# A two-layer tower on one core: expert weights stationary, loaded for each tile, and a rebuilt polynomial attention

**Trace summary.** The page is one execution under the profiler, slowest core; times in us unless marked ns, Lnnn a source line. Parts: engine busy times, 40 slices in busy tenths (PEclk is TensorE's granted clock), DMA queues, the critical chain, the costliest instruction groups (busy, mean ns, idle before and its releaser), DMA issues. The chain is left out here.

```text
span 1502.0 us, 18445 instructions
## 1 busy us (share of the span) xinstructions
PE 1289.3 (86%) x5444; PEld 637.4 (42%) x5445; DVE 736.0 (49%) x1345; ACT 577.4 (38%) x1076; POOL 259.3 (17%) x256
## 2 busy tenths in 40 slices
PE   0768999998999997699946879943999999999996
PEld 0431233232323253455523334521666666666664
DVE  6538777877887236256648796273111111111111
ACT  0330667676767742033313875010222222222221
POOL 7001100000000003713342000003222222222211
PEclk9985999999999998899977999966999999999998
DMA  3282830333030040222240000025111122111661
GB/s 101 73 201 105 192 44 3 44 44 45 3 43 2 1 152 15 105 71 81 83 154 9 1 0 1 22 90 191 19 29 22 22 60 74 22 23 27 227 232 14
DMA packets 53330, 99.40 MB, mean 66 GB/s; under 512 B 7918, under 2 KB 37806, under 8 KB 50960
## 3 DMA queue, kind: packets, MB, share of 16 engines
q1 hardware_dynamic: 41600, 77.24, 18.2%
q0 software_dynamic: 11664, 21.32, 6.2%
HBM read 68.26 MB, written 31.20 MB: 66 GB/s over the span
## 5 line engine op out<-in xcount | busy, mean ns | idle before, releaser
L534 DVE TENSOR_REDUCE NM<-banks 128x1 f32<-128x1024 f32 x256 | 301.2, 1218 | 83.1 <-PE banks L579 83.0
L512 ACT ACTIVATE arena<-banks 128x512 f32<-128x512 f32 x512 | 269.1, 601 | 113.1 <-PE banks L612 113.0
L1441 PE MATMUL banks<-arena 128*128 x624 | 276.1, 595 | 0.0
L1381 DVE TENSOR_TENSOR arena<-arena,banks 128x1024 f32<-128x1024 f32 x39 | 47.6, 1221 | 323.1 <-ACT arena L1329 323.1
L579 PE MATMUL banks<-arena 96*128 96x512 bf16 x512 | 173.1, 414 | 16.3 <-PEq L214 13.1
L1465 PE MATMUL banks<-arena 128*128 x780 | 182.3, 381 | 2.1 <-DVE arena L1396 0.8
L1441 PEld LDWEIGHTS banks<-arena 128*128 128x128 f32 x624 | 116.2, 191 | 131.9 <-issue 131.9
L612 PE MATMUL banks<-arena 99*128 99x512 bf16 x512 | 153.4, 386 | 11.1 <-DVE NM L534 9.2
L1465 PEld LDWEIGHTS banks<-arena 128*128 128x128 f32 x780 | 145.0, 190 | 39.3 <-issue 23.2
L621 PE MATMUL banks<-arena 128*32 128x512 f32 x1024 | 147.9, 612 | 0.0
L1329 ACT ACTIVATE arena<-banks 128x512 f32<-128x512 f32 x78 | 42.3, 595 | 245.2 <-PE banks L1441 245.2
(11 more groups left out here) (206 smaller groups left out, 1308.6 us busy)
## 6 DMA issues: line engine op xcount, KB each, us to landing
arena<-in_gu SPq DMA_DIRECT2D x8, 2048.0 KB, 8.5
arena<-qk_parts SPq DMA_DIRECT2D x96, 128.0 KB, 6.3
arena<-in_dn SPq DMA_DIRECT2D x8, 1024.0 KB, 11.0
qk_parts<-arena SPq DMA_DIRECT2D x16, 384.0 KB, 2.5
rows<-const SPq DMA_DIRECT2D x1, 5304.0 KB, 23.4
arena<-rows SPq DMA_DIRECT2D x39, 136.0 KB, 2.1
arena<-in_w SPq DMA_DIRECT2D x1, 4608.0 KB, 14.2
arena<-parts SPq DMA_DIRECT2D x8, 512.0 KB, 7.7
```

Of the source, the lines that this page charges most:

```text
L512: nc.scalar.activation(mem.e[:, u % 4, j * N:(j + 1) * N], mem.ps[:, pair_of(unit_mod(s, qb, u)).start + j, :], ACT.Exp).then_inc(exp_done, 1)
L534: nc.vector.tensor_reduce(mem.NM[:, qb, mb:mb + 1], mem.ps[:, pair, :], AX.XY, ALU.max, negate=True).then_inc(ms_free, 1)
L1441: ins = nc.tensor.matmul(mem.ps[:, GU[0] + q, :], xgT[:, p, k, :], w[:, k, q * N:(q + 1) * N], start=(k == 0), stop=(k == KD - 1))
```

**Starting point.**

- median of 3 runs: 1500.29 us (1499.65 to 1503.06)
- the profiled execution: 1503.8 us, span 1502.0 us
- busy share: PE, PEld, DVE, ACT, POOL: 86%, 42%, 49%, 38%, 17%
- gate and up load of one expert: 2048.0 KB, 8.5 us from issue to landing (median of 8)
- mean DMA rate over the span: 66 GB/s

**Task.**

```python
# polynomial (Chebyshev) attention, 16 heads of 16, 11 orders; B, S = 2, 1024
q, k, v = split(layernorm(h) @ w_in.T)
q = clip(q * 0.25, -1, 1); k = clip(k * 0.25, -1, 1)
tq = cheb_features(q, 11) * beta        # T0 = 1, T1 = x, Tm = 2 x T(m-1) - T(m-2)
tk = cheb_features(k, 11)
kv = einsum('bhskm,bhsv->bhkmv', tk, v)
h = h + einsum('bhsdm,bhdmv->bhsv', tq, kv) @ w_out.T
# Layer 1 experts: 8, two for each token, F = 1024
x = layernorm(h); combine = normalised top-2 of softmax(x @ gate_w.T)
gu = einsum('th,efh->etf', x, gate_up_w); gate, up = gu[..., :F], gu[..., F:]
out = einsum('etf,ehf->eth', up * gelu(gate), down_w)
h = h + einsum('eth,te->th', out, combine)
```

**Change tried.** In Layer 1 the gate and up matrices become the stationary operand, 128 columns at a time, and the rows the moving one, so that the activations come out already transposed. Every tile loads its gate and up matrices, into the place of its parity; all eight down matrices stay in SBUF. The router makes the list of tiles earlier and no longer the places of experts. In the polynomial attention one pass makes each order: the features are scaled and mixed products, and a table that folds in beta turns the sums to that basis. The output products run as 32x32 pieces.

```diff
@@ stage_experts, tensor engine
-                    pe.wait_ge(mem.w_loaded, 32 * of(0))
+                    pe.wait_ge(mem.gu_in[p], 8 * j - 8 * p + 16)
                     if not fixed(j) or j >= 1:
                         pe.wait_ge(hact_ready, j)
-                    buffer = nc.tensor.snap((of(0) + 1) % 2)
-                    w = mem.ring_gu[:, bass.ds(buffer, 1), :].rearrange("p o (k f) -> p (o k) f", k=KD)
-                    for q in range(4):
+                    for f in range(2 * FT):
+                        at = mem.ps[:, GU[0] + f // 4, (f % 4) * P:(f % 4 + 1) * P]
                         for k in range(KD):
-                            ins = nc.tensor.matmul(mem.ps[:, GU[0] + q, :], xgT[:, p, k, :],
-                                                   w[:, k, q * N:(q + 1) * N], start=(k == 0), stop=(k == KD - 1))
+                            ins = nc.tensor.matmul(at, mem.gu[:, p, k, f * P:(f + 1) * P], xgT[:, p, k, :],
+                                                   start=(k == 0), stop=(k == KD - 1))
+                        if f == FT - 1:
+                            ins.then_inc(gu_ps, 1)
...
-                    w2 = mem.ring_dn[:, bass.ds(nc.tensor.snap((e + 1) % 2), 1), :]
+                    w2 = mem.dn[:, bass.ds(e, 1), :]
...
-                if layer == 1 and turn:
-                    turn_activations(j - 1, (s - 1) % 2)
@@ stage_experts, sync
-                for o in range(1, NE):
-                    load_experts(nc, sp, mem, io, o)
+                def body(j, s, of, r=None, u=None):
+                    if not fixed(j) or 2 <= j < n_tiles:
+                        sp.wait_ge(gu_ps, PRODUCTS_1 * j - PRODUCTS_1)
+                        load_gate_up(sp, mem, io, of(0), s % 2)
+
+                steps(body, nc.sync)
@@ stage_experts, scalar and vector
-                        act.wait_ge(gu_ps, j + 1)
+                        act.wait_ge(gu_ps, 2 * j + 1)
...
-                        nc.vector.tensor_tensor(hact[:, p, :], g[:, p, :],
+                        nc.vector.tensor_tensor(hT[:, p, :, :].rearrange("p c t -> p (c t)"), g[:, p, :],
                                                 mem.ps[:, GU[1]:GU[1] + 2, :].rearrange("p a b -> p (a b)"),
                                                 ALU.mult).then_inc(hact_ready, 1)
@@ router, sync
-                sp.wait_ge(places_ready, 1)
-                load_experts(nc, sp, mem, io, 0)
+                sp.wait_ge(tab_ready, 1)
+                word = sp.value_load(mem.tab[0:1, 0, 0:1], min_val=0, max_val=2 ** 24 - 1)
+                for j in range(2):
+                    load_gate_up(sp, mem, io, tile_expert(nc, sp, word, j + 1), j)
+                for e in range(NE - DN_EARLY - 1, NE - DN_EARLY):
+                    load_down(sp, mem, io, e)
@@ stage_chebyshev, scalar
-                nc.scalar.activation(order(c, m), order(c, m // 2), ACT.Square).then_inc(squared, 1)
-                act.wait_ge(squared, n)
-                nc.scalar.activation(order(c, m), order(c, m), ACT.Identity, scale=2.0,
-                                     bias=mem.const[:, K_MINUS:K_MINUS + 1]).then_inc(even_ready, 1)
+                half = order(c, m // 2)
+                if m in (4, 8):
+                    ins = nc.scalar.activation(order(c, m), half, ACT.Square, scale=2.0,
+                                               bias=mem.const[:, K_MINUS:K_MINUS + 1])
+                else:
+                    ins = nc.scalar.activation(order(c, m), half, ACT.Square, scale=1.0 if m == 2 else 4.0)
+                ins.then_inc(even_ready, 1)
@@ stage_chebyshev, vector
-                nc.vector.tensor_tensor(order(c, m), order(c, lo), order(c, lo + 1), ALU.mult).then_inc(product, 1)
-                dve.wait_ge(product, n)
-                nc.vector.scalar_tensor_tensor(order(c, m), order(c, m), 2.0, order(c, 1), ALU.mult,
-                                               ALU.subtract).then_inc(odd_ready, 1)
+                nc.vector.scalar_tensor_tensor(order(c, m), order(c, even), -0.5, order(c, other), ALU.add,
+                                               ALU.mult).then_inc(odd_ready, 1)
...
             def assemble(b):
-                block = mem.const[:, K_BLOCK:K_BLOCK + P]
+                block = mem.const[:, K_BLOCK:K_BLOCK + 32]
+                dve.wait_ge(sums_turned, 2 * b + 2)
                 for o in range(2):
...
+                    for first, n, x0 in ((0, len(EVENS), 0), (1, len(ODDS), len(EVENS) ** 2)):
+                        t = terms[:, 0:n * 32 * n].rearrange("p (y c x) -> p y c x", y=n, c=32)
+                        g = mix[:, o, x0:x0 + n * n].rearrange("p (y x) -> p y x", y=n)
+                        own = turned_kv[:, 2 * b + o, first:M:2, :].rearrange("p x c -> p c x")
+                        link(nc.vector.tensor_tensor(t, g[:, :, None, :].broadcast_to([P, n, 32, n]),
+                                                     own[:, None, :, :].broadcast_to([P, n, 32, n]), ALU.mult))
+                        link(nc.vector.tensor_reduce(mixed_kv[:, first:M:2, :], t, AX.X, ALU.add))
+                    nc.vector.tensor_tensor(kv[:, o, b, :, :], mixed_kv, block[:, None, :].broadcast_to([P, M, 32]),
+                                            ALU.mult).then_inc(kv_ready, 1)
...
-                if c in (2, 4):
-                    assemble(c // 2 - 1)
+                if c == 4:
+                    turn_sums(0)
+                    turn_sums(1)
+                    assemble(0)
+                if c == 6:
+                    assemble(1)
+                    clip(7)
@@ stage_chebyshev, tensor
                     for h in range(2):
-                        ins = nc.tensor.matmul(mem.ps[:, 2 * o + h, :], kv[:, o, b, m, :],
-                                               order(c, m)[:, h * N:(h + 1) * N], start=(m == 0), stop=(m == M - 1))
+                        for g in range(G32):
+                            rows, j = slice(32 * g, 32 * g + 32), (g + h) % G32
+                            ins = nc.tensor.matmul(mem.ps[32 * j:32 * j + 32, 2 * o + h, :], kv[rows, o, b, m, :],
+                                                   order(c, m)[rows, h * N:(h + 1) * N], start=(m == USE_ORDER[0]),
+                                                   stop=(m == USE_ORDER[-1]))
```

More of the change, by code:

```diff
@@ L83 @@
 ARENA = 35840
+EVENS, ODDS = (0, 2, 4, 6, 8, 10), (1, 3, 5, 7, 9)
+MIX = len(EVENS) ** 2 + len(ODDS) ** 2
+SQUARES = (2, 4, 8, 6, 10)
+PRODUCTS = (3, 5, 7, 9)
+USE_ORDER = (0, 1, 2, 3, 4, 5, 8, 7, 6, 9, 10)
 class Arena:
@@ L694, in project_and_add @@
             ins = nc.tensor.matmul(mem.ps[:, i // 2, (i % 2) * D:(i % 2 + 1) * D], aT[:, k, i * P:(i + 1) * P],
-                                   w[:, k, :], start=(k == 0), stop=(k == KD - 1))
+                                   w(i)[:, k, :], start=(k == 0), stop=(k == KD - 1))
         ins.then_inc(done, 1)
@@ L743, in stage_router @@
     else:
-        places_ready, rows_ready, rows_out = sem(t + "places"), sem(t + "rows"), sem(t + "rows_out")
+        tab_ready, rows_ready, rows_out = sem(t + "tab"), sem(t + "rows"), sem(t + "rows_out")
         tile_known, row_known, marked = sem(t + "tile_known"), sem(t + "row_known"), sem(t + "marked")
@@ L760, in _ @@
                 sp.dma_start(mem.b1, io["b1"].partition_broadcast(P)).then_inc(mem.experts_in, 16)
+            else:
+                for e in range(NE - DN_EARLY - 1):
+                    load_down(sp, mem, io, e)
             for c in range(NC):
@@ L921, in _ @@
             small = mem.small
-            tiles, base, has, order = small[:, 0, :], small[:, 1, :], small[:, 2, :], small[:, 3, :]
+            tiles, base = small[:, 0, :], small[:, 1, :]
             link(nc.vector.tensor_copy(small[:, 4, :], n_of))
@@ L962, in pack @@
                     link(nc.vector.scalar_tensor_tensor(words, words, 16.0, of(i), ALU.mult, ALU.add))
-                link(nc.vector.tensor_copy(mem.tab[:, 0:layer + 1, :], words))
+                link(nc.vector.tensor_copy(mem.tab[:, 0:1, :], words))
             def number_tiles():
@@ L980, in _ @@
             if layer == 1:
[L981 to L1009, removed]
                 find_slots()
@@ L1024, in _ @@
                                         row_f[:, :, None].broadcast_to([P, NS, P]), ALU.is_equal).then_inc(row_known, 1)
+                number_tiles()
+                nc.vector.memset(mem.r2[:, :], 0.0).then_inc(tab_ready, 1)
                 dve.wait_ge(found_ready, 1)
@@ L1130, in gather_rows, with load_down, tile_expert, load_gate_up @@
         in_offset=bass.IndirectOffsetOnAxis(ap=ids.bitcast(U32), axis=0)).then_inc(mem.loaded1[s], 16)
[L1133 to L1145, removed]
+def load_down(engine, mem, io, e):
+    engine.dma_start(mem.dn[:, e, :], io["dn"][e, :, :]).then_inc(mem.dn_in, 16)
+def tile_expert(nc, engine, word, nibble):
+    return nc.s_assert_within(engine.snap((word // 16 ** nibble) % 16), 0, NE - 1,
```

(173 more changed lines are left out.)

80 lines of the change are left out of this document (37 added, 43 removed).

**After the run.** Run time went down by 3.9%.

The changed kernel takes 1441.11 us (median of 4 runs, 1439.5 to 1445.97) against 1499.97 us: a ratio of 0.961, 95% interval 0.9583 to 0.9637. The profiled execution has a span of 1444.1 us against 1502.0 us, 57.9 us less.

| stretch | before, us | after, us | difference |
|---|---|---|---|
| start of the span to the first k and v projection | 804.2 | 807.5 | +3.3 |
| from there to the end of the last sum | 78.4 | 59.8 | -18.6 |
| from there to the output projection | 84.0 | 63.0 | -21.0 |
| output projection and router, to the first expert product | 73.1 | 75.1 | +2.0 |
| Layer 1 experts, to the end | 462.2 | 438.7 | -23.5 |

The account below looks back on a forecast made before the run. The prediction took TensorE to bound the Layer 1 experts and VectorE to hold up TensorE in the attention. Gains of 18 + 2 + 7 + 6 summed to 33 us off, giving 1467 us, range 1436 to 1505.

Parts of the forecast that it names:

- its 20 us for the expert tiles: Layer 1 experts: 18 us gained over 39 tiles without transposes, plus 2 us from the tail's dropped transpose and copy.
- its 7 us for the attention: Polynomial attention: net 7 us gained, after the longer assembly and dearer output products are taken off.
- its 6 us for the router: Router: 4 us of vector steps dropped ahead of the first tile, plus 2 us for the earlier table.
- added 1 us to four of 19 us: Attention output products: 32x32 pieces cost the same columns, near a quarter of a full pass each; 1 us added.
- 15 us gained up to the last sum: Polynomial attention: half the elementwise passes go, so TensorE waits less for VectorE; 15 us gained.
- less 7 us for the longer assembly: Polynomial attention: the longer assembly before the first output product costs 7 us.
- 114 ns for a pass of 128 columns: Expert gate and up product: 64 passes with own loads at 114 ns, 7.3 us, 0.4 us more.
- a gain of 0.45 us a tile or 18 us over 39 tiles: Expert tiles: removed transposes outweigh the slower gate and up product, about 0.45 us a tile, 18 us in all.
- 2 us at the end: Tail of the expert stage: one transpose and copy fewer, 2 us gained.
- The prediction's own rival: Expert product: load-bound passes spaced 140 ns, product 9.0 us, 39 tiles lose 48 us, about 1530 us; slower given 0.19.
- The loads for every tile are hidden, as forecast: Expert weights: 2048 KB every tile in 8.5 us, hidden with two places behind 11 us of TensorE work.
- 4 us of them from vector steps that go: Router: 4 us of vector steps disappear ahead of the first tile.

**Why the prediction was right in direction and short in size.**

The main cause of the gain is one the prediction left out: the four output products of the polynomial attention take half their time, about 9.7 us each in place of about 19 us, because eight 32x32 pieces stream through TensorE side by side. With that undone and all else kept, 35 of the 59 us are lost again.

The prediction added up to 33 us. By the starts of the stages its 20 us for the expert tiles became 23.5 us, its 7 us for the attention 39.6 us, and its 6 us for the router a loss of 2.0 us. The measured 1441.1 us lies in the stated range, 1436 to 1505 us, 5 us above its fast end, but nothing in the sum led there: the range held by its width and not by the mechanism.

- **The output products were mis-sized.** The prediction held that in 32x32 pieces they cost the same columns, and added 1 us to four of 19 us. They took 9.67 us, and 12.65 us the first time; from the start of the first to the output projection 52.1 us in place of 84.1 us. The step that failed was to take four pieces at a time, a quarter of a full pass for each, as the sums over k had shown with 77 ns a pass for pieces of 32 output columns over all 128 rows. The change sends the second half of the columns from the same 32 rows to other output columns of the array, so that eight pieces run together: 176 passes in 9.67 us are 55 ns each, an eighth of the 430 ns of a full pass. With both halves sent to the same four places, nothing else changed, an output product took 19.09 us and the kernel 1476.4 us against 1441.1 us, 35 us more. That places work in parallel is what the Trainium skill's page "TensorEngine Tiling (Array Packing)" says under "Key Properties" (different tiles can execute in parallel), and this run agrees: 9.67 us with other places, 19.09 us with the same.
- **The halved elementwise work paid as forecast, the wait behind it cost more.** The prediction had 15 us gained up to the last sum, less 7 us for the longer assembly behind it (VectorE's making of the matrices for the output products). The stretch up to the last sum became 18.6 us shorter: 13.6 us of TensorE's waits, and 4.9 us of busy time that the prediction did not have, at a mean granted clock of 0.99 in place of 0.89. That the last sum also ended 15 us earlier in the execution, at 867.4 us against 882.6 us, agrees with the forecast by luck, as the attention began 3.3 us later in that execution. Behind the sum TensorE waited 10.82 us for VectorE's assembly and ran the next 12.65 us at a mean granted clock of 0.76, some 14 us in place of 7. With one half of the assembly moved ahead of the last sum the attention took 5.8 us less, and the kernel 1431.7 us, 9.4 us less: that much could be had back from the wait, between 5.8 and 9.4 us.
- **The expert tiles were sized well.** The prediction had 114 ns for a pass of 128 columns with its own load, a gain of 0.45 us a tile or 18 us over 39 tiles, and 2 us at the end. A pass takes 112 ns, a tile 10.82 us against 11.40 us, a gain of 0.58 us, and the stage 23.5 us less; the end itself gave about 0.6 us (from the start of the last but one down product to that of the last, 4.72 us against 5.33 us). The prediction's own rival, that such a pass is bound by its load, was right about the mechanism and wrong about the price of 140 ns: with only 64 columns streamed the product took 7.26 us against 7.31 us, so it is bound by its loads, but these follow each other every 112 ns though each is recorded as 192 ns long. The Trainium skill's page "TensorE: Matmul & The Clock Gate" gives, under "LDWEIGHTS (loading the stationary operand)", a load time of columns over 1.2 in ns, which is 107 ns here as an estimate; the measured spacing at full granted clock, 112 ns, is a little above it.
- **The loads for every tile are hidden, as forecast.** Without those from the third tile on the kernel took 1439.7 us against 1441.1 us, with intervals that overlap, and the tile kept its 10.82 us.
- **The router went the other way.** The prediction had 6 us gained, 4 us of them from vector steps that go. Those 4 us did come: the first gather of rows is issued 60.3 us after the output projection begins, in place of 64.2 us. But the stretch from the output projection to the first expert product grew from 73.1 to 75.1 us, since the first gathers landed 8.6 us after their issue in place of 2.8 us, behind 5 MB of weights queued just ahead of them; the prediction had put nothing for that. With only the first 2 MB ahead they landed in 5.0 us and the first tile started 5.8 us earlier.
- **Split.** The attention alone, put into the kernel before, gave 39 us (1462.1 us against 1501.1 us); the experts and the router together gave the other 21 us.

**What to carry to other kernels.**

Cut block-diagonal products into 32x32 pieces only together with a choice of places: pieces that share a place of the array queue, and the time halves when a second stream from the same 32 rows goes to other output columns. When elementwise work is halved, look at what VectorE must do between the last input and the first use, since a wait there costs its length (10.82 us here) and then a lower clock in the work behind it (1.4 to 3.0 us here). Loads that are hidden in steady state can still sit in front of the small transfers that start a stage.

**What the runs showed of the hardware that was not expected.**

- Eight 32x32 fp32 pieces of 512 columns in flight take 55 ns a pass, two streams on each group of 32 rows; four take 108 ns (19.09 us for 176).
- A weight load of 128 fp32 columns is recorded as 192 ns and yet follows the one before by 112 ns, whether 128 or 64 columns stream behind it. At a granted clock of 0.50 the spacing was 213 ns.
- With half of the columns streamed, the granted clock stayed at 0.50 (the lower level, 1.2 GHz) for the first 29 us of the experts, though PE shows 28 us busy. With all columns the first product also begins at 0.50, and took 9.75 us and the second 7.38 us; without the loads from the third tile on the same two took 9.76 and 7.38 us, so the missing loads are not the reason. With half of the columns there is one run, and the cause was not tried further.
- The normalisation of the first four row tiles on VectorE took 6.4 us in all seven kernels with the rebuilt attention, in place of 3.98 us, and from its start to the first projection it is 12.6 us in place of 10.2 us. GpSimd was multiplying the new table for 3 us of that time. Whether that is the reason was not tried.
